# Third stage of a fused decoder layer: weights loaded a stage earlier, first exponentials in another place, GpSimd's row and v's bias handled elsewhere

### What does this kernel compute?

```python
def _mha(x, Wqkv, bqkv, Wo, bo):        # x: (4, 512, 256), S = 4, B = 512
    qkv = x @ Wqkv.T + bqkv
    q, k, v = jnp.split(qkv, 3, axis=-1)
    q, k, v = (to_heads(q), to_heads(k), to_heads(v))      # 4 heads of 64
    scores = jnp.einsum('bhqd,bhkd->bhqk', q, k) * (1.0 / np.sqrt(hd))   # 4 x 4
    att = jax.nn.softmax(scores, axis=-1)
    o = jnp.einsum('bhqk,bhkd->bhqd', att, v)
    return o.transpose(2, 0, 1, 3).reshape(S, B, D) @ Wo.T + bo
y = _layer_norm(x + _mha(x, ...), g1, be1)
z = _layer_norm(y + _moe(y, Wg, W1, b1, W2, b2), g2, be2)
```

### What does the change do?

The tensors that the third stage reads first (weights, biases, the first norm's factors, the ranks) are laid out behind the second stage's memory and loaded at that stage's start, on the same queue, ahead of the loop over head pairs; the second norm's factors move to the later group of loads. The bias of v is no longer a matmul: since the weights of a softmax sum to one, it is added where the attention's output, turned, is copied out of PSUM. On ScalarE the first exponentials move ahead of the copies of group 1. VectorE does all 4 batch rows: the products as 4 instructions in a row with one signal, and the sums and the adds of all rows as one instruction each. GpSimd keeps only the powers.

```diff
+PAD_C = 2944
-        bqkv = sb("bqkv", [P, 3 * D], ctx=ctx_c)
-        bq_r = sb("bq_r", [64, 3 * D], F32R, ctx=ctx_c)
+        bq_r = sb("bq_r", [64, 2 * D], F32R, ctx=ctx_c)
...
+        above_b = sb("above_b", [P, PAD_C], ctx=ctx_c)
+        wqkv_c = sb("wqkv_c", [P, KT, 3 * D], ctx=ctx_c)
...
@@ SyncE, start of stage 2
                 sp.dma_start(bo_b[:, :], row(io["b_bo"], D)).then_inc(load_b, 16)
+                for dst, src in ((wqkv_c, "c_wqkv"), (wo_c, "c_wo"), (wg_c, "c_wg")):
+                    sp.dma_start(dst[:, :, :], io[src].rearrange("(k p) n -> p k n", p=P)).then_inc(load_c, 16)
+                for dst, src, n in ((bqk, "c_bqk", 2 * D), (bo_c, "c_bo", D), (g1, "c_g1", D), (be1, "c_be1", D),
+                                    (rank, "rank", E)):
+                    sp.dma_start(dst[:, :], row(io[src], n)).then_inc(load_c, 16)
+                sp.dma_start(bv_c[:, :], io["c_bv"]).then_inc(load_c, 16)
@@ SyncE, start of stage 3
-                for dst, src in ((wqkv_c, "c_wqkv"), (wo_c, "c_wo"), (wg_c, "c_wg")):
-                    sp.dma_start(dst[:, :, :], io[src].rearrange("(k p) n -> p k n", p=P)).then_inc(load_c, 16)
-                for dst, src, n in ((bqkv, "c_bqkv", 3 * D), (bo_c, "c_bo", D), (g1, "c_g1", D), (be1, "c_be1", D),
-                                    (g2, "c_g2", D), (be2, "c_be2", D), (rank, "rank", E)):
-                    sp.dma_start(dst[:, :], row(io[src], n)).then_inc(load_c, 16)
+                for dst, src, n in ((g2, "c_g2", D), (be2, "c_be2", D)):
+                    sp.dma_start(dst[:, :], row(io[src], n)).then_inc(load_e, 16)
@@ GpSimd
-                    score_prod_pool(p)
-                    if p > 0:
-                        power(TPB + p - 1)
-                    weigh_pool(p)
-                power(2 * TPB - 1)
+                    power(TPB + p)
@@ ScalarE
-                        a.activation(oT_c[:, k, :], ps[:, 6 + k, :], ACT.Copy).then_inc(c_oT, 1)
+                        a.activation(oT_c[:, k, :], ps[:, 6 + k, :], ACT.Identity, bias=bv_c[:, k:k + 1]).then_inc(c_oT, 1)
...
                 uT_out(1)
+                exp_c(0)
                 qkv_out(1)
                 uT_out(2)
-                exp_c(0)
                 oT_c_out(0)
@@ VectorE, scores
-                        v.wait_ge(c_o, (B - 1) * p)
-                    score_prod(p, 0)
-                    score_prod(p, 1)
-                    score_sum(p, 0)
-                    score_prod(p, 2)
-                    score_sum(p, 1)
-                    score_sum(p, 2)
-                    score_sum(p, 3)
-                    v.wait_ge(c_sc, p * B + B)
+                        v.wait_ge(c_o, p)
+                    for s in range(B):
+                        last = v.tensor_tensor(prod[:, s, :, :], qkv[:, p, :, D:2 * D],
+                                               qkv[:, p, s, 0:D].unsqueeze(1).broadcast_to([P, B, D]), ALU.mult)
+                    last.then_inc(c_prod, 1)
+                    v.wait_ge(c_prod, p + 1)
+                    v.tensor_reduce(sc[:, p, :, :, :].rearrange("p s k h -> p (s k h)"),
+                                    prod[:, :, :, :].rearrange("p s k (h d) -> p (s k h) d", h=HC), AX, ALU.add)\
+                        .then_inc(c_sc, 1)
@@ VectorE, weighing
-                    weigh_c(v, p, 0).then_inc(c_av, 1)
...
-                    add_rest(v, p, 2).then_inc(c_o, 1)
+                    for s in range(B):
+                        last = v.tensor_tensor(prod[:, s, :, :].rearrange("p k (h d) -> p k h d", h=HC),
+                                               qkv[:, p, :, 2 * D:3 * D].rearrange("p k (h d) -> p k h d", h=HC),
+                                               sc[:, p, s, :, :].unsqueeze(3).broadcast_to([P, B, HC, DC]), ALU.mult)
+                    last.then_inc(c_av, 1)
+                    v.wait_ge(c_av, p + 1)
+                    v.tensor_tensor(prod[:, :, 0:2, :], prod[:, :, 0:2, :], prod[:, :, 2:4, :], ALU.add).then_inc(c_half, 1)
                     if p >= 2:
                         v.wait_ge(c_otr, KT * (p - 1))
+                    v.wait_ge(c_half, p + 1)
+                    v.tensor_tensor(o_c[:, p % 2, :, :], prod[:, :, 0, :], prod[:, :, 1, :], ALU.add).then_inc(c_o, 1)
@@ TensorE
-                        pe.matmul(ps[:, 4 + t // 2, half], ones_r[:, :], bq_r[:, 2 * D:3 * D], start=True, stop=False)
                         for k in range(KT):
                             last = pe.matmul(ps[:, 4 + t // 2, half], uT[:, k, t * P:(t + 1) * P], wqkv_c[:, k, 2 * D:3 * D],
-                                             start=False, stop=k == KT - 1)
+                                             start=k == 0, stop=k == KT - 1)
```

More of the change, by code:

```diff
@@ L170, in build @@
         ctx_c = ExitStack()
-        wqkv_c = sb("wqkv_c", [P, KT, 3 * D], ctx=ctx_c)
-        wo_c = sb("wo_c", [P, KT, D], ctx=ctx_c)
-        wg_c = sb("wg_c", [P, KT, E], ctx=ctx_c)
-        bqkv = sb("bqkv", [P, 3 * D], ctx=ctx_c)
[L175 to L178, removed]
-        bq_r = sb("bq_r", [64, 3 * D], F32R, ctx=ctx_c)
+        bq_r = sb("bq_r", [64, 2 * D], F32R, ctx=ctx_c)
         ones_r = sb("ones_r", [64, P], F32R, ctx=ctx_c)
@@ L198, in build @@
         lgi = sb("lgi", [P, NT], ctx=ctx_c)
+        above_b = sb("above_b", [P, PAD_C], ctx=ctx_c)
+        wqkv_c = sb("wqkv_c", [P, KT, 3 * D], ctx=ctx_c)
+        wo_c = sb("wo_c", [P, KT, D], ctx=ctx_c)
+        wg_c = sb("wg_c", [P, KT, E], ctx=ctx_c)
+        bqk = sb("bqk", [P, 2 * D], ctx=ctx_c)
+        bv_c = sb("bv_c", [P, KT], ctx=ctx_c)
+        bo_c = sb("bo_c", [P, D], ctx=ctx_c)
+        g1 = sb("g1", [P, D], ctx=ctx_c)
+        be1 = sb("be1", [P, D], ctx=ctx_c)
+        rank = sb("rank", [P, E], ctx=ctx_c)
         ctx_c.close()
@@ L274, in build @@
         c_qkv_ps, c_qkv = sem("c_qkv_ps"), sem("c_qkv")
-        c_prod, c_prod_pool, c_sc, c_max, c_exp_in, c_exp = (sem("c_prod"), sem("c_prod_pool"), sem("c_sc"), sem("c_max"),
-                                                             sem("c_exp_in"), sem("c_exp"))
+        c_prod, c_sc, c_max, c_exp_in, c_exp = sem("c_prod"), sem("c_sc"), sem("c_max"), sem("c_exp_in"), sem("c_exp")
         c_sum, c_inv, c_att = sem("c_sum"), sem("c_inv"), sem("c_att")
         c_av, c_half, c_o = sem("c_av"), sem("c_half"), sem("c_o")
-        c_av_pool, c_half_pool, c_o_pool = sem("c_av_pool"), sem("c_half_pool"), sem("c_o_pool")
         c_otr, c_oT, c_proj, c_sumr, c_cen, c_y = sem("c_otr"), sem("c_oT"), sem("c_proj"), sem("c_sumr"), sem("c_cen"), sem("c_y")
@@ L362, in ln_transpose @@
                 last.then_inc(ln_tr[s], 1)
[L365 to L375, removed]
         def row(ap, n):
@@ L531, in power @@
                     g.tensor_tensor(rstd_c[:, n, :], ve_c[:, n, :], neg_half[:, 0:B], ALU.pow).then_inc(c_rstd, 1)
-                def score_prod_pool(p):
-                    s = B - 1
-                    g.wait_ge(c_qkv, 6 * p + B)
-                    if p > 0:
[L537 to L551, removed]
                 for n in range(TPB):
@@ L803, in yT_out @@
                                  ps[:, 6, 0:B * E].rearrange("p (s e) -> p s e", e=E), ACT.Copy).then_inc(c_lg_out, 1)
+                a.wait_ge(load_c, 16 * 9)
                 uT_out(0)
@@ L1057, in _ @@
             if last_stage >= 3:
-                v.wait_ge(load_c, 160)
+                v.wait_ge(load_c, 16 * 9)
                 v.wait_ge(c_setup, 2)
-                v.tensor_copy(bq_r[0:1, :], bqkv[0:1, :]).then_inc(c_setup, 1)
+                v.tensor_copy(bq_r[0:1, :], bqk[0:1, :]).then_inc(c_setup, 1)
                 v.wait_ge(c_setup, 3)
-                v.tensor_tensor(bq_r[32:33, :], bqkv[32:33, :], cast(bq_r[0:1, :]), ALU.subtract).then_inc(c_setup, 1)
+                v.tensor_tensor(bq_r[32:33, :], bqk[32:33, :], cast(bq_r[0:1, :]), ALU.subtract).then_inc(c_setup, 1)
                 v.tensor_copy(ones_r[:, :], cast(ones_r[:, :])).then_inc(c_setup, 1)
@@ L1089, in residual @@
                                     bo_c[:, :].unsqueeze(1).broadcast_to([P, B, D]), ALU.add).then_inc(c_res, 1)
[L1091 to L1101, removed]
                 def scores_c(p):
@@ L1105, in scores_c @@
                     if p > 0:
-                        v.wait_ge(c_o, (B - 1) * p)
-                    score_prod(p, 0)
-                    score_prod(p, 1)
-                    score_sum(p, 0)
-                    score_prod(p, 2)
-                    score_sum(p, 1)
-                    score_sum(p, 2)
-                    score_sum(p, 3)
-                    v.wait_ge(c_sc, p * B + B)
+                        v.wait_ge(c_o, p)
[7 more added lines that the diff above has]
+                        .then_inc(c_sc, 1)
+                    v.wait_ge(c_sc, p + 1)
                     v.tensor_reduce(scm[:, p, :, :], sc[:, p, :, :, :].rearrange("p s k h -> p s h k"), AX, ALU.max)\
@@ L1133, in weigh_all @@
                     v.wait_ge(c_att, p + 1)
-                    n = (B - 1) * p
```

(17 more changed lines are left out.)

### Where does the old version spend its time?

How to read it: one execution, slowest core, us unless ns; L and a number is a source line. 1 busy time by engine, 2 the same in 40 slices (tenths; PEclk the granted TensorE clock), 3 DMA queues, 4 the chain that set the end, 5 groups by cost and what they waited for, 6 DMA issues and landing times.

```text
span 2651.5 us, 34984 instructions
## 1 busy us (share of the span) xinstructions
PE 2153.5 (81%) x11262; PEld 1421.7 (54%) x11262; DVE 1491.6 (56%) x2194; ACT 1278.0 (48%) x2324; POOL 733.9 (28%) x763
## 2 busy tenths in 40 slices
PE   4437777748999999999999999999999966846891
PEld 2225565625655655656656556556556543546881
DVE  4877767645646646556556556466466537930115
ACT  1236666615655655655656556556556531202220
POOL 1223434331322312312312213213223122323223
PEclk8659999969999999999999999999999987858996
DMA  1000000001101001001001001011010020006882
GB/s 54 0 0 0 0 0 0 0 28 32 44 26 47 30 26 51 26 26 51 26 26 51 26 26 51 26 34 43 26 50 27 26 72 11 0 30 248 305 291 87
DMA packets 75130, 127.51 MB, mean 48 GB/s; under 512 B 7521, under 2 KB 59361, under 8 KB 69217
## 3 DMA queue, kind: packets, MB, share of 16 engines
q1 hardware_dynamic: 66944, 71.65, 8.6%
q0 software_dynamic: 8160, 55.54, 6.0%
HBM read 116.95 MB, written 10.22 MB: 48 GB/s over the span
## 4 chain that ended last, share of the span: by engine, by line
PE 53%; DVE 18%; issue 12%; ACT 9%; DMA 3%; POOL 2%; SPq 1%; DVEq 1%; POOLq 0%; ACTq 0%
PE ps L1469 13%; PE ps L1442 11%; PE ps L1417 9%; PE ps L1520 5%; ACT prob_a L668 3%; PE ps L1666 3%; ACT q_dup L738 3%; DVE q_dup L1015 3%; DMA ys<-sorted_y 2%; DVE k_st L1025 2%; DVE nmax L992 2%; PE ps L1529 2%; DVE nmax_a L933 2%; PE ps L1380 2%; PE ps L1361 2%
## 5 line engine op out<-in xcount | busy, mean ns | idle before, releaser
L521 POOL TENSOR_SCALAR prob<-prob,rinv 128x1536 f32<-128x1536 f32 x256 | 396.6, 1549 | 1169.3 <-DVE rinv L997 1169.3
L1442 PE MATMUL ps<-k_st,q_dup 128*128 128x512 f32 x1536 | 465.9, 422 | 62.9 <-DVE k_st L1025 51.8
L719 ACT ACTIVATE prob<-ps,nmax 128x1536 f32<-128x1536 f32 x256 | 394.8, 1542 | 205.1 <-DVE nmax L992 205.1
L992 DVE TENSOR_REDUCE nmax<-ps 128x1 f32<-128x1536 f32 x256 | 448.1, 1750 | 74.4 <-PE ps L1442 58.4
L1469 PEld LDWEIGHTS ps<-ident,prob 128*128 128x128 f32 x3072 | 362.1, 141 | 188.7 <-issue 100.5
L1469 PE MATMUL ps<-ident,prob 128*128 128x128 f32 x3072 | 445.2, 277 | 10.2 <-ACT probT L730 8.1
L730 ACT ACTIVATE probT<-ps 128x512 f32<-128x512 f32 x512 | 288.5, 595 | 316.3 <-PE ps L1469 316.3
L1520 PE MATMUL ps<-probT,v_b 128*64 128x512 f32 x1536 | 343.7, 596 | 0.3 <-DVE probT L1007 0.3
L1007 DVE COPY probT<-ps 128x512 f32<-128x512 f32 x256 | 177.1, 692 | 280.5 <-PE ps L1469 280.5
L1442 PEld LDWEIGHTS ps<-k_st,q_dup 128*128 128x128 f32 x1536 | 261.2, 190 | 136.6 <-DVE k_st L1025 69.2
L1015 DVE SCALAR_TENSOR_TENSOR q_dup<-ps,q_dup 64x512 fp32r<-64x512 f32 x128 | 88.2, 689 | 245.5 <-ACT q_dup L738 242.5
(11 more groups left out here) (211 smaller groups left out, 2878.8 us busy)
## 6 DMA issues: line engine op xcount, KB each, us to landing
memT<-in_ctxT SPq DMA_DIRECT2D x32, 1024.0 KB, 5.5
wq_s<-in_b_wq SPq DMA_DIRECT2D x32, 128.0 KB, 2.2
wk_s<-in_b_wk SPq DMA_DIRECT2D x32, 128.0 KB, 2.3
wm_s<-in_b_wm SPq DMA_DIRECT2D x32, 128.0 KB, 2.5
wv_s<-in_b_wv SPq DMA_DIRECT2D x32, 128.0 KB, 5.3
wo_s<-in_b_wo SPq DMA_DIRECT2D x32, 128.0 KB, 2.1
sorted_y<-zeros SPq DMA_DIRECT2D x1, 2944.0 KB, 11.1
ys<-sorted_y SPq DMA_DIRECT2D x23, 128.0 KB, 2.9
```

Of the source, the lines that this page charges most:

```text
L521: g.tensor_scalar(prob[:, u % NPROB, :], prob[:, u % NPROB, :], rinv[:, u:u + 1], 1.0, ALU.mult, ALU.mult)\
L719: a.activation(prob[:, u % NPROB, :], ps[:, 3 * (u % 2):3 * (u % 2) + 3, :], ACT.Exp, bias=nmax[:, u:u + 1], accum_out=rsum[:, u:u + 1]).t ...
L992: v.tensor_reduce(nmax[:, u:u + 1], ps[:, 3 * (u % 2):3 * (u % 2) + 3, :] .rearrange("p a n -> p (a n)"), AX, ALU.max, negate=True).then_i ...
L1442: last = pe.matmul(ps[:, 3 * (u % 2) + c, :], q_dup[:, h, part, qt * P:(qt + 1) * P], k_st2[:, h, c * 512:(c + 1) * 512], start=part == 0, ...
```

### How fast was the old version?

| what | value |
|---|---|
| median of 3 runs | 2660.48 us (2657.99 to 2666.28) |
| profiled execution, its own time | 2653.42 us |
| its span in the trace | 2651.5 us |
| busy in the span: TensorE / VectorE / ScalarE / GpSimd | 81% / 56% / 48% / 28% |
| busy from 2140 to 2400 us (260 us): TensorE / VectorE / ScalarE / GpSimd | 156.84 / 144.36 / 42.90 / 74.72 us |
| mean granted TensorE clock, 2140 to 2400 us | 0.72 of full speed |
| granted clock, 2240 to 2260 us | 0.57 |

### Did it help?

The edit saved 1.7% of the run time.

The changed kernel takes 2616.49 us (median of 4 runs, 2609.19 to 2619.01) against 2659.23 us (2657.47 to 2666.28) of the kernel before on the same chip: 42.7 us less, ratio 0.983 with a 95% interval of 0.9802 to 0.9858.

What follows compares the result with a forecast made beforehand. The prediction took a VectorE and TensorE chain with two holes to bound stage 3, TensorE becoming the limit between positions once they were gone. It summed 18.5 + 15 = 33.5 us less, so about 2627 us, range 2617 to 2637.

Steps and rivals of the forecast that it cites:

- The wait for the loads: Start of stage 3: VectorE idles 19.52 us until the last small weight load; fetching in stage 2 saves about 18.5 us.
- The early loads cost nothing in stage 2: Start of stage 2: its own weights, queued behind, have 38 us of slack against some 10 to 15 us of delay.
- The wait for the exponentials: Stage 3: VectorE waits 12.48 us for first exponentials behind ScalarE's copies of the second position; moving them up saves about 12 us.
- GpSimd slows VectorE: Stage 3: weighing product takes 1.96 us beside working GpSimd, about 1.15 us alone; VectorE nets 2 to 3 us per position.
- TensorE becomes the limit once the holes are gone, so only 15 of 29 us count: Stage 3: TensorE must finish the second position's projections before the first output projection; of 12 + 11 + 6 us, 15 count.
- 11 us of VectorE's own work: Stage 3: VectorE's net gain of 2 to 3 us per position with all four rows, entered as 11 us.
- 6 us of bias matmuls: Stage 3: TensorE loses the 16 bias matmuls of v, 6.1 us.
- The way to no gain: Stage 3: products keep 1.96 us, VectorE's positions grow 6 us each, output projections delayed; about 2663 us; within 0.3% 0.03, slower 0.01.

Runs made afterwards that it cites:

- the six altered kernels: The changed kernel with one part altered each: loads late, exponentials late, v's bias by matmul, GpSimd busy on scratch, row 3 on GpSimd, row by row; 2615.18 to 2634.60 us.

### Why the prediction had the side right and the size wrong

The kernel went from 2659.23 to 2616.49 us, 42.7 us, where 33.5 us were forecast. The main cause of the gain is the middle of the third stage, which became 24.6 us shorter (143.14 to 118.51 us in the profiles); next comes the hole in front of it, 18.6 us. In the middle, two parts carry it: with the first exponentials put back alone the stage is 11.5 us longer, and with one of four batch rows given back to GpSimd alone it is 10.0 us longer. v's bias as matmuls again makes it 5.9 us longer in the trace. The three add to 27.4 us, a little more than the whole, so their effects overlap; how, no run here shows.

**The wait for the loads, 18.5 us.** Right in the trace. VectorE's first instruction of the stage waited 19.51 us before and 0.91 us after. Put back alone, the late loads take away 13.7 us of the kernel's gain.

**The early loads cost nothing in stage 2.** Missed by about 2 us. The prediction looked at the weights that follow them in the queue, which have 34 us of slack. It didn't look at the transfers issued just before: GpSimd's first power waits for a bias vector, and between its issue and that power 5.7 us passed where it had been 3.8.

**The wait for the exponentials, 12 us.** The size was right: 12.48 us became 0.32, and with the first exponentials put back alone the stage is 11.5 us longer.

**GpSimd slows VectorE.** Right, and close to the size it was given. The mean weighing product went from 1964 to 1221 ns (estimated 1150); four rows of weighing and adds take 8.2 us (2208.99 to 2217.20) where about 8 were forecast and three rows took 11.7. With VectorE's program left alone and GpSimd set to work on memory that nobody reads, the product took 2046 ns and the kernel 2634.6 us, which takes away 21 of the 42.7 us. This shows that VectorE is slowed by GpSimd working at the same time. The 21 us are the price of that work on top of four rows on VectorE; what the change gained by taking the row from GpSimd is the 10.0 us of the stage above. The rows of the kernel before show how:

```profile
2244.96 2.56 DVE L375 TENSOR_TENSOR o_c<-prod 128x256 f32<-128x256 f32 x1
...
2331.77 0.41 DVE L375 TENSOR_TENSOR o_c<-prod 128x256 f32<-128x256 f32 x1
...
2244.10 3.13 POOL L538 TENSOR_TENSOR prod<-qkv 128x1024 f32<-128x1024 f32 x1
```

GpSimd's score product ran from 2244.10 to 2247.23 us. VectorE's add of 256 columns, 0.41 us long in the last group, where GpSimd has nothing left to do, started at 2244.96 and took 2.56 us, to 2247.52: it ended only when GpSimd's instruction was over. The Trainium skill states in "SBUF — State Buffer", section "Who interferes with whom", that a VectorE instruction with two SBUF inputs contends with a GpSimd instruction that reads SBUF, and that the port pair that the two engines share is an exclusive lock. The traces here agree, with the 2.56 us against 0.41.

**TensorE becomes the limit once the holes are gone, so only 15 of 29 us count.** This is the step that failed. The prediction had 12 us of the hole, 11 us of VectorE's own work and 6 us of bias matmuls, and took 14 us off, because TensorE would have to finish the second group's projections before the first output projection. The stage gave 24.6 us. TensorE of the changed kernel around that point:

```profile
2215.29 1.04 PE L1502 MATMUL ps<-ident,xn_c 128*128 128x128 f32 x8
2217.26 1.09 PE L1534 MATMUL ps<-ident,o_c 128*128 128x128 f32 x8 [0.93 <-DVE o_c L1102]
2219.27 3.72 PE L1539 MATMUL ps<-wo_c,oT_c 128*128 128x256 f32 x16 [0.92 <-ACT oT_c L763]
```

It had finished the second group's projections and even the turns of the third group's input at 2216.33 us, and then stood for 0.93 us until VectorE's attention output came. Before the other three output projections it waited for VectorE too (1.26, 0.69 and 2.88 us). VectorE works with one pause of 0.32 us from the first product to the last weighing, and its period from residual add to residual add is 25.3 to 25.4 us. So the two terms of VectorE, 12 and 11 us, counted almost in full: 23 us against the 24.6 measured.

The prediction names no pace for TensorE; whoever takes one from the trace before gets it too slow for this place:

```profile
2249.44 1.97 PE L1585 MATMUL ps<-ident,o_c 128*128 128x128 f32 x8 [13.63 <-DVE o_c L375]
2252.10 6.48 PE L1590 MATMUL ps<-wo_c,oT_c 128*128 128x256 f32 x16 [0.69 <-ACT oT_c L795]
```

There TensorE had stood 13.63 us, and the matmuls of the first output projection took 6.48 us; after, with TensorE idle only briefly before, they took 3.72 us. TensorE of the changed kernel in windows (us, then busy us and count of TensorE, its weight loads, VectorE, ScalarE, GpSimd, then the granted clock, DMA share, GB/s):

```profile
2217.00:2223.00 6.00, 4.82 (x25) 3.89 (x25) 5.86 (x6) 1.33 (x3) 0.00 (x0) 1.00 0.01 3
2223.00:2239.00 16.00, 14.75 (x52) 8.20 (x52) 15.52 (x29) 5.46 (x11) 1.17 (x1) 1.00 0.00 0
2239.00:2245.30 6.30, 3.92 (x24) 3.43 (x24) 6.16 (x5) 1.89 (x4) 0.00 (x0) 0.75 0.00 0
```

and the same part of the kernel before:

```profile
2236.70:2258.60 21.90, 8.47 (x25) 6.59 (x25) 20.98 (x21) 1.45 (x3) 9.25 (x4) 0.61 0.00 1
```

The first output projection runs at the full 2.4 GHz after (1.00) and in a stretch of 0.61 before. With the first exponentials put back alone, TensorE stood 10.10 us and the same matmuls took 6.22 us again. So the hole had also slowed the engine that was expected to become the limit. This holds for the first projection: the second and third took 5.52 and 5.15 us after (6.62 and 6.16 us before), though TensorE stood only 1.26 and 0.69 us ahead of them.

Two more numbers judge the step. With the exponentials alone put back the whole hole is lost, 11.5 us of the stage, and not a fraction. But with v's bias matmuls alone put back TensorE is late by 3.73 and 1.78 us and the stage is 5.9 us longer, in part because its second and third output projections took 6.51 and 6.54 us there. So TensorE was close to the limit, and the full account is neither "VectorE alone" nor "TensorE": VectorE sets the pace as long as TensorE is rid of those matmuls.

**The way to no gain.** It asked that the products keep 1.96 us because GpSimd wasn't the cause. They took 1.22 us. Its time of 2663 us isn't worked out: the 24 us that it names on top of 2627 us make 2651 us, and counted twice 2675 us. With VectorE's work row by row in place of batched the kernel took 2616.01 us and the stage 118.74 us (118.51 us batched), so the form of VectorE's instructions is no cause that these runs can measure.

**What no part of the forecast had.** The matmuls behind the mask took 3.1 us less in the profile after (11.03 against 14.14 us of VectorE waiting), at a granted clock of 0.66 and not 0.50. This isn't tied to the change: of the six altered kernels, one shows 11.03 us and five 14.14. And the stretch from the counts to the end took 280.4 us before and 284.4 after, and 280.1 to 288.3 us in the six altered kernels, with the same instructions; why it varies is open. A difference of a few us between two single profiles has to be looked up in the stage where it arises.

### What carries over to other kernels?

Before a row of elementwise work is given to GpSimd to take it off VectorE, look at the mean time of VectorE's own two-input instructions while GpSimd works: one of four rows handed over made the stage 10 us longer here. A hole in the engine that sets the pace is worth its full length, and a little more where filling it also keeps TensorE at its high clock (9.49 us of hole cost 11.5 us of the stage here); a forecast must not take the next engine's pace from rows where it had been idle. When loads are moved ahead, look at what is waited for just before them in the queue as well as behind.

### What did the runs show that I had not expected?

- **GpSimd's work for one group cost VectorE's weighing 5.3 us.** VectorE's weighing products and adds of one group took 13.5 us beside GpSimd's work on scratch memory (7.95 + 4.31 + 1.23) and 8.1 us without (4.63 + 2.29 + 1.22).
- **The issue of a load can be long when a large transfer stands before it.** The first weight load of stage 3 took 4.32 us to issue behind the 2.9 MB fill with zeros; at the start of stage 2 the same load took 0.43 us. After the change the 4.73 us fall on the second norm's factors, which nobody waits for at that time. The first line is of the kernel before, the others of the changed one:

```profile
2173.30 4.32 SPq L422 DMA_DIRECT2D wqkv_c<-in_c_wqkv  x1
...
2176.36 0.39 SPq L414 DMA_DIRECT2D sorted_y<-zeros  x1
2176.80 4.73 SPq L417 DMA_DIRECT2D g<-in_c_g  x1
```

- **The bias in ScalarE's copy isn't free, but small.** A copy of 128x512 from PSUM took 597 ns, with the bias read from a column of SBUF 687 ns, twice per group. The Trainium skill says in "ScalarE: Activation LUTs", section "What ACT_TABLE_LOAD costs", that each pointer operand of an activation adds about 93 ns; the 90 ns here agree.
